# Ending TensorE's loop body within the output projection, with both key projections together and the adapter's two matmuls around attend

**Trace summary.** The page is one execution under the profiler, slowest core; times in us unless marked ns, Lnnn a source line. Parts: engine busy times, 40 slices in busy tenths (PEclk is TensorE's granted clock), DMA queues, the critical chain, the costliest instruction groups (busy, mean ns, idle before and its releaser), DMA issues.

```text
span 151.3 us, 6003 instructions
## 1 busy us (share of the span) xinstructions
PE 137.1 (91%) x2568; PEld 99.7 (66%) x2568; DVE 118.1 (78%) x186; ACT 108.1 (71%) x184; POOL 59.3 (39%) x71
## 2 busy tenths in 40 slices
PE   6989955965999999999999999999999999999890
PEld 3688644854487747875787668667866686757660
DVE  1130999789287989799979987999899977977643
ACT  3348566982788869886998798888898898655310
POOL 7920431550064830574057505650556055605000
PEclk9955999999999999999999999999999999999999
DMA  4810216104740775069305940594048400840303
GB/s 120 330 73 0 71 72 144 41 4 105 260 129 4 208 225 109 0 188 255 94 0 173 249 115 2 157 252 128 2 141 232 132 0 2 219 145 4 135 3 139
DMA packets 7757, 17.64 MB, mean 117 GB/s; under 512 B 1208, under 2 KB 2104, under 8 KB 7744
## 3 DMA queue, kind: packets, MB, share of 16 engines
q1 hardware_dynamic: 7312, 16.42, 38.2%
q10 hardware_dynamic: 432, 1.05, 1.8%
HBM read 9.05 MB, written 4.22 MB: 88 GB/s over the span
## 4 chain that ended last, share of the span: by engine, by line
PE 81%; DVE 9%; issue 4%; ACT 2%; POOL 2%; DVEq 0%; ACTq 0%
PE ps_proj L338 18%; PE ps_att L407 17%; PE ps_scores L357 10%; PE ps_att L384 9%; PE ps_scores L368 5%; PE ps_adapter L462 5%; PE ps_att L399 4%; PE ps_adapter L473 4%; PE ps_proj L293 2%; PE ps_att L429 2%; PE ps_adapter L306 2%; DVE key_k L797 2%; POOL key_q L718 2%; DVE keyT L778 1%; DVE att L837 1%
## 5 line engine op out<-in xcount | busy, mean ns | idle before, releaser
L718 POOL TENSOR_TENSOR key_q<-keyT,bit_mask 128x512 f32<-128x512 f32 x30 | 32.1, 1090 | 61.5 <-DVE keyT L778 61.4
L608 ACT ACTIVATE key_k<-keyT 32x512 f32<-32x512 f32 x60 | 37.7, 628 | 4.9 <-DVE keyT L778 4.4
L338 PE MATMUL ps_proj<-w_k,xT 128*128 128x256 f32 x128 | 32.4, 400 | 1.2 <-ACT ps_proj L563 1.2
L338 PEld LDWEIGHTS ps_proj<-w_k,xT 128*128 128x128 f32 x128 | 24.5, 200 | 5.0 <-issue 1.3
L407 PE MATMUL ps_att<-attT,w_o 128*128 128x512 f32 x56 | 25.8, 604 | 1.5 <-ACT attT L616 0.7
L577 ACT ACTIVATE probsT<-ps_scores,bit_mask 128x512 f32<-128x512 f32 x32 | 19.2, 679 | 1.5 <-PE ps_scores L368 1.5
L357 PE MATMUL ps_scores<-key_k,key_q 128*32 128x64 f32 x1024 | 17.1, 219 | 3.4 <-issue 1.4
L357 PEld LDWEIGHTS ps_scores<-key_k,key_q 128*32 128x32 f32 x1024 | 15.4, 108 | 6.2 <-issue 3.9
L407 PEld LDWEIGHTS ps_att<-attT,w_o 128*128 128x128 f32 x56 | 10.1, 189 | 12.7 <-issue 10.2
L384 PEld LDWEIGHTS ps_att<-val_k,probsT 128*32 128x32 f32 x1024 | 15.2, 108 | 3.0 <-issue 2.9
L384 PE MATMUL ps_att<-val_k,probsT 128*32 128x64 f32 x1024 | 16.7, 219 | 0.1
(11 more groups left out here) (84 smaller groups left out, 182.3 us busy)
## 6 DMA issues: line engine op xcount, KB each, us to landing
xT<-in_x SPq DMA_DIRECT2D x8, 512.0 KB, 3.3
val_k<-val SPq DMA_DIRECT2D x32, 128.0 KB, 2.4
out<-out_sb SPq DMA_DIRECT2D x16, 256.0 KB, 2.5
row_bc<-batch_rows SPq DMA_DIRECT2D x8, 320.0 KB, 4.7
key_row_bc<-batch_rows SPq DMA_DIRECT2D x6, 128.0 KB, 4.4
adapter_sb<-in_adapter ACTq DMA_DIRECT2D x1, 513.0 KB, 4.3
wT<-in_wT ACTq DMA_DIRECT2D x2, 256.0 KB, 4.7
style_sb<-in_style SPq DMA_DIRECT2D x1, 262.0 KB, 3.8
```

What stands on the lines that cost most here:

```text
L338: last = nc.tensor.matmul(ps_proj[:, b, u * F:(u + 1) * F], xT[:, k, t * P:(t + 1) * P], w_k[:, k, :], start=False, stop=(k == KC - 1), sk ...
L608: last = nc.scalar.activation(key_k[part, b, a], keyT[part, b], ACT.Copy)
L718: last = nc.gpsimd.tensor_tensor(key_q[:, b, :, u, :].rearrange("p r (x l) -> p x r l", l=PAIRS), keyT[:, b], bit_mask[:, u:u + 1].unsquee ...
```

**Timings so far.**

| What | Value |
|---|---|
| Time, median of 3 runs | 155.17 us (153.74 to 158.28) |
| The profiled execution: its own time | 153.78 us |
| Its span in the trace | 151.3 us |
| Granted TensorE clock, mean of the span | 0.977 |
| TensorE matmul busy | 137.1 us (91%) |
| VectorE busy | 118.1 us (78%) |
| ScalarE busy | 108.1 us (71%) |
| GpSimd busy | 59.3 us (39%) |
| DMA, mean | 117 GB/s |
| Chain that ended last, by engine | PE 81%, DVE 9%, issue 4%, ACT 2%, POOL 2% |

**Task.**

```python
style = s @ aff_w.T + aff_b                       # key weights and output weights, each
w_mod = w[None] * style[:, None, :]
w_mod = w_mod * rsqrt(sum(w_mod * w_mod, axis=2) + EPS)[:, :, None]
kx = einsum('bni,boi->bno', x, w_mod_k) + k_b     # 16 heads of 16; q = k = v = kx
scores = einsum('bnhd,bnjd->bnhj', q, k) / sqrt(16)   # heads against heads, per token
att = einsum('bnhj,bnjd->bnhd', softmax(scores), v).reshape(B, N, 256)
x = x + einsum('bni,boi->bno', att, w_mod_o) + o_b
down = relu(einsum('bsd,bdh->bsh', x, down_project * (c @ down_gamma) + c @ down_beta))   # 256 -> 64
x = x + x + einsum('bsh,bhd->bsd', down, up_project * (c @ up_gamma) + c @ up_beta)       # 64 -> 256
```

**Change tried.** The output projection is cut in two: the matmuls of the first half of the contraction (k = 0) are issued at the end of a pass, those of the second half (k = 1) at the start of the next. The wait for each half of `attT` stands ahead of the matmul that needs it. In a pass the second tile's key projection follows the first directly, down comes ahead of attend and up directly behind it. VectorE's stream has the second key tile and the values ahead of the attention tokens, and ScalarE's has hidden ahead of the output weights.

```diff
@@ -399,15 +399,16 @@
                         last = nc.tensor.transpose(dst, src.rearrange("p d h -> p (d h)"), ident[:, :])
                     last.then_inc(attT_mm, 1)
 
-            def output_projection(e):
+            def output_projection_begin(e):
                 pe.wait_ge(wo_ready, after(e, 1, 1))
-                pe.wait_ge(attT_ready, after(e, 2, 2))
-                for k in range(KC):
-                    for m in range(KC):
-                        last = nc.tensor.matmul(ps_att[:, m, :], w_o[:, k, m * P:(m + 1) * P], attT[:, k, :],
-                                                start=(k == 0), stop=(k == KC - 1))
-                        if k == KC - 1:
-                            last.then_inc(oproj_mm, 1)
+                for m in range(KC):
+                    pe.wait_ge(attT_ready, after(e, 2, m + 1))
+                    nc.tensor.matmul(ps_att[:, m, :], w_o[:, 0, m * P:(m + 1) * P], attT[:, 0, :], start=True, stop=False)
+
+            def output_projection_end(m):
+
+                nc.tensor.matmul(ps_att[:, m, :], w_o[:, 1, m * P:(m + 1) * P], attT[:, 1, :],
+                                 start=False, stop=True).then_inc(oproj_mm, 1)
 
             def last_transpose_att(e, u):
 
@@ -491,15 +492,17 @@
             condition_rows()
 
             def step(e):
-                output_projection(e + -1)
+                for m in range(KC):
+                    output_projection_end(m)
                 transpose_probs(e)
                 project(e + 1, 0)
-                attend(e)
                 project(e + 1, 1)
                 adapter_down(e + -1)
+                attend(e)
+                adapter_up(e + -1)
                 transpose_att(e)
-                adapter_up(e + -1)
                 scores(e + 1)
+                output_projection_begin(e)
 
             scores(0)
             project(1, 0)
@@ -508,9 +511,11 @@
             attend(0)
             scores(1)
             transpose_att(0)
+            output_projection_begin(0)
             with pe.Fori(0, B - 2) as count:
                 step(Batch(count, 1))
-            output_projection(B - 2)
+            for m in range(KC):
+                output_projection_end(m)
             transpose_probs(B - 1)
             adapter_down(B - 2)
             attend(B - 1)
@@ -664,8 +669,8 @@
                 place_probs(e, 0)
                 place_probs(e, 1)
                 spread_keys(e + 1, 0)
+                hidden(e - 1)
                 output_weights(e)
-                hidden(e - 1)
                 spread_keys(e + 1, 1)
                 evacuate_attT(e)
                 if e + 2 < B:
@@ -936,11 +941,11 @@
                 residual(e - 1)
                 row_sums(e)
                 keys(e + 1, 0)
+                keys(e + 1, 1)
+                values(e + 1)
                 for u in range(NU):
                     attention_tokens(e, u)
                 normalise(e)
-                keys(e + 1, 1)
-                values(e + 1)
                 if e + 2 < B:
                     key_weights(e + 2)
                 finish(e - 1)
```

**Outcome.** The edit cost 2.5% of the run time.

The changed kernel took 158.60 us (median of five runs, 157.09 to 161.20) against 153.74 us for the kernel before (median of five, 153.44 to 158.28). Some executions of either kernel are in a slower state, and the ratios in this document compare the fast ones alone: here it is 1.0251, with a 95% interval of 1.0166 to 1.0336. The change makes the kernel slower by about 2.5%, roughly 3.9 us.

What follows compares the result with a forecast made beforehand. The prediction took a closed loop of TensorE and VectorE work, 15.44 us a pass, as the bound, growing by 1.1 us. Six passes give 6.6 us, about 5.6 counted, on 155.2: 160.8 us, range 157.5 to 163.0.

Steps and rivals of the forecast that it cites:

- the ring: Mid-loop, TensorE and VectorE work from one attention-token transpose to the next closes on itself, as long as a pass: 15.44 us.
- TensorE's wait behind attend: Behind attend only up covers tokens and normalise, 2.56 us of VectorE; claimed already counted in the pass, so not added.
- The ring grows by 1.1 us a pass: Key tile and values leave, 1.83 us less; second key projection and down join, 2.93 us more: 16.54 us a pass.
- Six passes carry the growth: Over the loop, 6 x 1.1 = 6.6 us, counted as about 5.6 for possible slack in first pass and tail.
- Splitting the output projection: At the loop's end, claimed to move that end but add no matmul; no time counted for it.
- The other side: TensorE's unchanged work sets the pass, VectorE's key work fits existing waits: about 155 us, or 154.5; within 2% given 0.09.

**Why the prediction was right, and where a step of it was not.**

The direction and the range were right: 160.8 us (157.5 to 163.0) was forecast, and 158.60 us measured, 2.5% (1.7 to 3.4%) above the kernel before. The forecast put 5.6 us on a base of 155.2 us, the median of the first three runs; the growth was 3.9 us, on 153.74 us. The main cause of the measured slowdown is the work that now stands ahead of attend. TensorE runs the second key projection and down, 3.46 us for both projections and 1.01 us for down, before attend, where only one projection of 1.73 us stood. Behind attend it keeps only up, 1.11 us, to cover tokens and normalise on VectorE, and waits 4.5 us for normalise over six passes, where it did not wait before. A pass of the loop grew from 15.44 to 16.14 us. Two loops of nearly the same length set it, and it takes both to undo it. The one, called the ring here, runs through the probability transposes, the projections, down and attend on TensorE, then tokens, normalise, key weights, finish and shift on VectorE, then the exponentials on ScalarE. The other is TensorE's own operations with its wait for normalise behind attend. With VectorE's finish (the last residual sum of a batch) moved out of the ring, a pass stayed at 16.13 us; with TensorE's wait for normalise taken out of the other, by transposing the tokens undivided, at 16.11 us; with both, it fell to 15.34 us and the time to 154.14 us, that of the kernel before (154.11 us beside it).

**A closed ring of TensorE and VectorE is as long as a pass.** This was right but for a little slack. In the kernel before, the last exponential released the weight loads of the probability transposes at 87.89 us, but TensorE's matmuls ran on from the output projection until 88.25 without a gap, and were busy for 61.15 of the 61.68 us of four passes: there TensorE's own order was the bound, and the ring barely shorter. In the changed kernel the ring binds too. With the wait for normalise gone, TensorE waited some 0.9 us a pass for the exponentials at the end of this ring ((5.8 - 1.4) / 5), and the pass did not fall. With down alone ahead of attend, on the kernel before, a pass grew by 0.81 of down's 1.01 us, with VectorE waiting 1.84 us for attend, where it had waited 0.74.

**TensorE's wait behind attend is the same ring seen from TensorE, and isn't added.** This is the step that failed. It was right not to add the wait, but it is not the same ring: it is a loop of its own, TensorE's operations of a pass and the wait for normalise. With finish's 1.2 us taken out of the ring this wait stayed at 4.5 us over six passes, and the pass at 16.13 us. With only the two key projections put together ahead of attend, and the second key tile and the values ahead of the tokens on VectorE, the ring's sum gave 15.53 us and the pass was 16.40 us, with 6.5 us of waits for normalise. There the keys and the values also held up the tokens on VectorE. So the ring was a bound from below, and it was luck that the other loop turned out as long, and no longer: nothing in the forecast sized it.

**The ring grows by 1.1 us a pass, to 16.54 us.** This term was mis-sized: the ring grew by 0.70 us. Between the two kernels' traces, stretch by stretch:

| Stretch of the ring | Before, us | Forecast, us | After, us |
|---|---|---|---|
| Probability transposes to tokens | 4.35 | 7.28 | 7.09 |
| Tokens and normalise | 2.56 | 2.56 | 2.82 |
| Second key tile and values | 1.83 | 0 | 0 |
| Key weights, finish | 3.07 | 3.07 | 2.68 |
| Shift, exponentials | 3.63 | 3.63 | 3.55 |
| Sum | 15.44 | 16.54 | 16.14 |

The last stretch also holds what slack there is. The two projections in one run took 3.46 us, not 1.73 + 1.92 = 3.65. The key weights took 1.56 us where they had taken 1.96, and normalise 1.55 where it had taken 1.29, with GpSimd's work now beside normalise and at another place beside the key weights (the last section has the sizes). Durations of rows were carried over as if they belonged to the operation alone.

**Six passes carry the growth, 6.6 us, less 1.0 us of slack at the ends.** The six passes grew by 5.5 us and the end gave back 1.8. In the run with finish moved, which has the passes of the changed kernel and, like the kernel before, a clock of 1.00 in all of them, the first pass is 17.35 us against 15.32 before (+2.0), the five behind it are 16.13 against 15.43 (+3.5 in all), and the way to the last tokens is 13.01 against 14.82 (-1.8), since the second projection and down of the last pass now lie ahead of its attend, and the last batch has no key projection. That is +3.7 us, near the 3.9 us that the ratio gives (0.0251 x 153.74).

**Splitting the output projection adds no matmul.** This was right, and the cut gives back a little: with the output projection whole again at the start of a pass, a pass is 16.35 us instead of 16.14, and a gap of 0.15 us behind scores returns.

**The other side, the time stays at about 155 us because TensorE's own order sets the pass.** It did not happen, though TensorE's order was the bound before and is one of the two after: work that is unchanged in sum lost its cover, and a sum of operations alone does not show that.

**What to carry to other kernels.**

Where two closed loops through a pass are equally long, shortening either does nothing, and the chain that was followed back names only one of them: look for idle time on every engine of the other way before you call it slack. When an operation is moved ahead of another in an in-order stream, count both what it delays and what it no longer covers, and take the longest loop that results. The costs of the parts of a reordering need not add: down alone ahead of attend cost 0.81 us a pass, the second key projection alone ahead of attend, with the second key tile and the values ahead of the tokens on VectorE, 0.96, and the change with both in it, less its cut of the output projection, 0.91. With down ahead of attend too, the tokens wait for attend, and the keys and values that had held them up on VectorE fit into that wait.

**What the runs showed of the hardware.**

The length of two VectorE operations depended on what GpSimd did beside them. The two key-weight operations of a pass took 0.88 us where GpSimd was idle (with the second key projection alone moved ahead of attend, and the second key tile and the values ahead of the tokens), 1.56 us in the changed kernel, beside GpSimd's scaling of the adapter's weights, and 1.96 us in the kernel before, from 81.38 us on, where GpSimd was still placing queries for the first microsecond of them, and then began on the adapter's weights. GpSimd's lines at these places, from the kernel before, the changed kernel and the run with the second key projection alone moved, where the key weights ran from 83.32 to 84.20 us:

```profile
80.34 2.04 POOL L718 TENSOR_TENSOR key_q<-keyT,bit_mask 128x512 f32<-128x512 f32 x2 [1.97 <-DVE keyT L778]
...
86.95 1.18 POOL L711 TENSOR_TENSOR w_up<-adapter_sb,row_bc 128x256 f32<-128x256 f32 x1
...
85.36 0.47 POOL L705 TENSOR_TENSOR w_down<-adapter_sb,row_bc 128x128 f32<-128x128 f32 x1 [3.21 <-PE ps_adapter L473]
```

Normalise took 1.29 us with GpSimd idle, 1.55 us in the changed kernel, and 2.11 us where it stood behind the key weights, beside GpSimd's adapter weights. Finish, which reads one tensor in SBUF and one in PSUM, took 1.27 us beside GpSimd's adapter weights in the kernel before and 1.28 us with GpSimd idle, behind the shift. The key weights and normalise read two tensors in SBUF, and GpSimd's operations read SBUF too. The Trainium skill, "SBUF — State Buffer", section "Who interferes with whom", states that a VectorE instruction with two SBUF inputs contends with a GpSimd instruction that reads SBUF. This case's traces agree, with these numbers.
